# A graph network's second layer with a gather ring of 8 superchunks, and five experts' weights loaded while it runs

## The diff under test

The second layer uses the ring of 8 superchunks of the first, `G`, behind `xnT`, and no longer the ring of 16 over it. Its opening also waits for the first layer's sums. The memory of `xnT` then takes the weights of five experts of 1 MB each (`EARLY = 5`), which SyncE loads inside the layer, ahead of handing on superchunks 23, 47, 71, 95 and 119, and behind them the experts' bias. The other three experts' weights reach into the ring and are loaded after the last sum; these no longer wait for the last hidden layer but for the bias's split. The transfers of the slots get semaphores of their own.

```diff
@@ -31,8 +31,8 @@
 PAD_NODE = TILES * P - 1
 CHUNKS = -(-EDGES // P)
 ITEMS = SUPER + TILES - 1
-RING, RING2 = 8, 16
-RINGS = RING, RING2
+RING = 8
+EARLY = 5
 PACK = 4
 HEADS, HD = 8, 32
 HID, NE = 1024, 8
@@ -198,9 +198,7 @@
         big = sb("big", [P, XN + RING * SC * C])
         ringf, late = big[:, XN:], big[:, XN + (RING - PACK) * SC * C:]
         G = ringf.bitcast(F16).rearrange("p (r j c) -> p r j c", r=RING, j=SC)
-        G2 = big[:, 0:RING2 * SC * C].bitcast(F16).rearrange("p (r j c) -> p r j c", r=RING2, j=SC)
-        GS = G, G2
-        assert XN + (RING - PACK) * SC * C >= max(WD, RING2 * SC * C) and NE * C <= PACK * SC * C
+        assert XN + (RING - PACK) * SC * C >= WD and (EARLY + 1) * HJ * C <= XN
         S = sb("S", [P, NS, SC, P], F16)
         edges = sb("edges", [P, 2, SUPER * SC])
         dsti, dst = edges[:, 0, :].bitcast(I32), edges[:, 1, :]
@@ -279,7 +277,7 @@
         xnS, m_x1, m_o, zd = (parts[n] for n in ("xnS", "m_x1", "m_o", "zd"))
 
         bias_f = mbuf[0:3, 0:BIAS]
-        fbd_f, fbd_t = late[0:3, 0:NE * C], w2r[0:3].rearrange("p h c -> p (h c)").bitcast(BF16)
+        fbd_f, fbd_t = big[0:3, EARLY * HJ * C:(EARLY + 1) * HJ * C], w2r[0:3].rearrange("p h c -> p (h c)").bitcast(BF16)
         ek, rk, kb, eq, rq, qb = (abuf[:, n, :] for n in range(6))
         HT = abuf[:, 0:4, :].rearrange("p a b -> p (a b)").rearrange("p (j t) -> p j t", j=HJ)
         Hb = mbuf[:, 0:HID]
@@ -381,12 +379,12 @@
 
         def ring(layer, c):
 
-            return (layer * SUPER + 1 + c) % RINGS[layer]
+            return (layer * SUPER + 1 + c) % RING
 
         d_x = [sem(n) for n in ("d_x0_w", "d_x1_w2", "d_x2_wd", "d_x3", "d_x4", "d_x5", "d_x6")]
         d_w, d_w2, d_wd = d_x[:3]
         X_IN = 16 * GROUP
-        d_g = [sem(f"d_g{r}") for r in range(RING2)]
+        d_g = [sem(f"d_g{r}") for r in range(RING + RB_SLOTS)]
         d_edges, d_bias, d_ck, s_gb2, d_fbd = (sem(n) for n in ("d_edges", "d_bias", "d_ck", "s_gb2", "d_fbd"))
         d_xst = [sem(f"d_xst{n}") for n in range(2)]
         d_x0 = sem("d_x0")
@@ -668,11 +665,17 @@
                 k = layer * SP_CHUNKS + q
                 e.wait_ge(d_row[k % 2], ROW_BASE + 16 * P * (k // 2 + 1))
                 e.wait_ge(p_slot, SLOT_BASE + k + 1)
-                e.dma_start(GS[layer][:, ring(layer, c), chunks(c)[-1] % SC, :], stage[k % 2]).then_inc(d_placed, 16)
+                e.dma_start(G[:, ring(layer, c), chunks(c)[-1] % SC, :], stage[k % 2]).then_inc(d_placed, 16)
                 e.wait_ge(d_placed, PLACED_BASE + 16 * (k + 1))
+
+            def load_expert(k):
+                e.dma_start(wd[:, k:k + 1, :, :].rearrange("p a j c -> p (a j) c"),
+                            w["fwd"][k:k + 1].rearrange("a (j p) c -> p (a j) c", p=P)).then_inc(d_wd, 16)
 
             def relays(layer):
                 for c in range(SUPER):
+                    if layer == 1 and c % 24 == 23 and c // 24 < EARLY:
+                        load_expert(c // 24)
                     if by_row(c):
                         place_rows(layer, c // (SP_TURNS + 1) - 1, c)
                     relay(layer, c)
@@ -688,15 +691,15 @@
 
             PMB.wait(e, "w2", TILES - 1)
             VD.wait(e, "res", TILES + 1)
+            AX1.wait(e, "xT", TILES - 1)
             for a, b in loads2:
                 e.dma_start(a[:] if not isinstance(a, bass.AP) else a, b).then_inc(d_w2, 16)
 
             relays(1)
             e.wait_ge(s_sum, NS + 2 * ITEMS)
-            AG2.wait(e, "g1", TILES - 1)
-            for k in range(NE):
-                e.dma_start(wd[:, k:k + 1, :, :].rearrange("p a j c -> p (a j) c"),
-                            w["fwd"][k:k + 1].rearrange("a (j p) c -> p (a j) c", p=P)).then_inc(d_wd, 16)
+            e.wait_ge(s_fbd, 1)
+            for k in range(EARLY, NE):
+                load_expert(k)
             for u in range(OB_SLOTS):
                 e.wait_ge(d_out[u], 16 * (SLOTS // OB_SLOTS))
 
@@ -751,8 +754,9 @@
                     e.wait_ge(pe_norm, TILES)
                 else:
                     AX1.wait(e, "xT", TILES - 1)
+                    e.wait_ge(s_sum, NS + ITEMS)
                     for c in range(2):
-                        e.memset(G2[:, ring(1, c), len(chunks(c)):, :].bitcast(F32), 0.0).then_inc(p_setup, 1)
+                        e.memset(G[:, ring(1, c), len(chunks(c)):, :].bitcast(F32), 0.0).then_inc(p_setup, 1)
                     e.wait_ge(d_h, 3 * OPENED + 16 * TILES)
 
                 e.wait_ge(d_src, 16)
@@ -760,18 +764,18 @@
                     r = ring(layer, c)
                     if c == RING and layer == 0:
                         e.wait_ge(s_free, 1)
-                    if c >= RINGS[layer]:
-                        n, left = divmod(c - RINGS[layer], PACK)
+                    if c >= RING:
+                        n, left = divmod(c - RING, PACK)
                         if left == 0:
                             of = TILES - 1 - n
                             word = e.value_load(free_words[0:1, of:of + 1], min_val=0, max_val=(1 << 24) - 1)
                         held = within(e, (word >> (6 * left)) & 63, TILES - 1)
-                        e.wait_ge(s_sum, held + (c + NS + 1 - RINGS[layer] + layer * ITEMS))
+                        e.wait_ge(s_sum, held + (c + NS + 1 - RING + layer * ITEMS))
                         hold(e)
                     if by_row(c):
                         e.sem_inc(p_slot, 1)
                     for n in gathered(c):
-                        e.indirect_dma_start(GS[layer][:, r, n % SC, :], None, table,
+                        e.indirect_dma_start(G[:, r, n % SC, :], None, table,
                                              bass.IndirectOffsetOnAxis(ap=srcx[:, n:n + 1], axis=0)).then_inc(d_g[r], 16)
 
             e.wait_ge(d_store2, 16 * TILES)
@@ -1622,14 +1626,14 @@
 
             def add_item(walk, layer):
 
-                slot = within(e, walk.c % RINGS[layer], RINGS[layer] - 1)
+                slot = within(e, walk.c % RING, RING - 1)
                 e.wait_ge(s_ready, walk.c)
                 e.wait_ge(VI.sems["S"], walk.s)
                 for j in range(SC):
                     if layer == 0:
                         e.matmul(CNT[:, 0:1], S[:, walk.u, j, :], ones16[:, 0:1], start=False, stop=False,
                                  skip_group_check=True)
-                    ins = e.matmul(AGG[:], S[:, walk.u, j, :], GS[layer][:, bass.ds(slot, 1), j, :].rearrange("p a c -> p (a c)"),
+                    ins = e.matmul(AGG[:], S[:, walk.u, j, :], G[:, bass.ds(slot, 1), j, :].rearrange("p a c -> p (a c)"),
                                    start=False, stop=False, skip_group_check=True)
                 PI.done(ins, "sum")
```

More of the change, by code:

```diff
@@ L461, in build @@
         s_perm, s_fbd = sem("s_perm"), sem("s_fbd")
-        assert RING2 - RING == RB_SLOTS
         d_rb = d_g[RING:]
-        RB_BASE = [16 * sum(len(gathered(c)) for c in range(SUPER) if ring(1, c) == RING + u) for u in range(RB_SLOTS)]
+        RB_BASE = [0] * RB_SLOTS
         def landed(layer, c):
```

## The program it belongs to

```python
def _sage_conv(x, src, dst, Wl, bl, Wr):          # 6250 nodes, 100000 edges, 256 features
    msg = x[src]
    agg = jax.ops.segment_sum(msg, dst, num_segments=N_NODES)
    cnt = jax.ops.segment_sum(jnp.ones((src.shape[0],), dtype=x.dtype), dst, num_segments=N_NODES)
    mean = agg / jnp.maximum(cnt, 1.0)[:, None]
    return mean @ Wl.T + bl + x @ Wr.T
...
h = jax.nn.relu(_sage_conv(x, src, dst, W1l, b1, W1r))
out = _sage_conv(h, src, dst, W2l, b2, W2r)
...
# the layer of experts, on every node's row
H = jax.nn.gelu(xf @ W1 + b1, approximate=False)   # 256 -> 1024
probs = jax.nn.softmax((H @ Wg + bg) / TEMP, axis=-1)
assign = jnp.argmax(probs, axis=-1)
for e in range(Wd.shape[0]):                       # 8 experts, 1024 -> 256
    y = H @ Wd[e] + bd[e]
    sel = (assign == e)[:, None]
    out = out + jnp.where(sel, probs[:, e:e + 1] * y, 0.0)
...
xn = _layernorm(x, axis=-1)
x = x + _L0_gnn_ref(xn, ...) + _L0_mix_ref(xn[None], ...)[0]
x = x + _L0_ffn_ref(_layernorm(x, axis=-1)[None], ...)[0]
```

## The kernel as it stood

| | |
|---|---|
| time, median of 3 runs | 2381.49 us |
| profiled execution: its span | 2377.5 us |
| TensorE busy | 1899.3 us (80%) |
| GpSimd busy | 1683.3 us (71%) |
| VectorE busy | 1154.7 us (49%) |
| ScalarE busy | 545.1 us (23%) |
| gathers of the second layer (GpSimd) | 771, 731.7 us busy, 242.7 us idle before them |
| first and last work of the second layer's gathers | 1072.39 and 2037.59 us (2036.64 + 0.95) |

### One profiled run, no edit

One profiled execution on the slowest core, in us unless ns is written; L12 is line 12 of the kernel. 1 busy time (PEld: TensorE's weight loads), 2 busy tenths in 40 slices (PEclk: granted clock), 3 DMA queues, 4 the chain that ended last, 5 costly groups with the idle time before them and its releaser, 6 DMA issues.

```text
span 2377.5 us, 54521 instructions
## 1 busy us (share of the span) xinstructions
PE 1899.3 (80%) x9541; PEld 1171.1 (49%) x9542; DVE 1154.7 (49%) x3216; ACT 545.1 (23%) x1242; POOL 1683.3 (71%) x1781
## 2 busy tenths in 40 slices
PE   3799999888788888786899999987665553679998
PEld 2356555554455555552455555444332221358887
DVE  8545554434577777774655455553332221442222
ACT  6434444333222222221122222221110000101111
POOL 6777777777777777757777777777777777256663
PEclk9999999999789998897999999998876665779999
DMA  7444444444444444434454545554444343375552
GB/s 218 137 131 131 134 131 127 129 127 123 136 141 140 138 135 142 140 102 140 150 164 153 163 153 162 153 154 137 133 131 121 117 121 108 111 245 179 165 164 72
DMA packets 168270, 336.21 MB, mean 141 GB/s; under 512 B 43125, under 2 KB 102999, under 8 KB 168117
## 3 DMA queue, kind: packets, MB, share of 16 engines
q0 software_dynamic: 86560, 245.35, 35.7%
q10 hardware_dynamic: 42774, 58.38, 7.2%
q1 hardware_dynamic: 38786, 31.12, 4.4%
HBM read 274.01 MB, written 58.75 MB: 140 GB/s over the span
## 4 chain that ended last, share of the span: by engine, by line
PE 41%; POOL 20%; issue 15%; DVE 14%; DVEq 4%; DMA 2%; ACT 1%; POOLq 1%; SPq 1%; ACTq 1%
POOL big L774 20%; PE bank L593 14%; PE bank L1867 8%; PE bank L1632 8%; PE bank L1855 2%; PE bank L1638 2%; PE bank L1790 2%; DVEq L527 1%; PE bank L1662 1%; PE bank L1657 1%; DVE m_s L1105 1%; DVE res L1135 1%; DVE bank L1099 1%; DVE lnt L1107 1%; DMA big<-hh_d,edges 1%
## 5 line engine op out<-in xcount | busy, mean ns | idle before, releaser
L774 POOL DMA_INDIRECT big<-xh_d,edges x771 | 737.5, 957 | 240.4 <-issue 227.8
L774 POOL DMA_INDIRECT big<-hh_d,edges x771 | 731.7, 949 | 242.7 <-issue 227.1
L1632 PE MATMUL bank<-big,S 128*128 x1960 | 583.9, 424 | 228.1 <-SPq L645 190.4
L977 DVE SCALAR_TENSOR_TENSOR S<-edges,tv,bank 128x512 f16<-128x512 f32 x490 | 365.4, 747 | 440.7 <-PE bank L1632 256.7
L1632 PEld LDWEIGHTS bank<-big,S 128*128 128x128 f16 x1960 | 203.1, 104 | 513.3 <-issue 371.1
L1630 PE MATMUL bank<-ones,S 128*128 128x1 f16 x980 | 166.4, 170 | 74.0 <-DVE S L977 42.9
L593 PE MATMUL bank<-turned,x1T 128*128 128x512 f32 x392 | 194.9, 619 | 0.0
L1630 PEld LDWEIGHTS bank<-ones,S 128*128 128x128 f16 x980 | 96.2, 98 | 87.7 <-issue 45.6
L1556 ACT ACTIVATE x1T<-bank 128x256 f32<-128x256 f32 x49 | 18.8, 383 | 505.9 <-PE bank L1638 499.7
L1353 DVE SCALAR_TENSOR_TENSOR big<-bank,prob_s,res 128x256 f32<-128x256 f32 x56 | 27.1, 484 | 183.0 <-PE bank L1869 183.0
L783 POOL DMA_INDIRECT res<-hx_d,node_g x56 | 54.1, 967 | 77.0 <-DVEq L1325 58.9
(11 more groups left out here) (242 smaller groups left out, 2896.8 us busy)
## 6 DMA issues: line engine op xcount, KB each, us to landing
hx_d<-mbuf ACTq DMA_DIRECT2D x49, 512.0 KB
big<-xh_d,edges POOLq DMA_INDIRECT x771
big<-hh_d,edges POOLq DMA_INDIRECT x771
st<-xh_d SPq DMA_DIRECT2D x768, 1.0 KB
ik<-hh_d SPq DMA_DIRECT2D x768, 1.0 KB
ik<-xh_d SPq DMA_DIRECT2D x640, 1.0 KB
st<-hh_d SPq DMA_DIRECT2D x640, 1.0 KB
big<-in_fwd_dram SPq DMA_DIRECT2D x8, 1024.0 KB, 11.8
```

Source lines behind the costliest of these rows:

```text
L774: e.indirect_dma_start(GS[layer][:, r, n % SC, :], None, table, bass.IndirectOffsetOnAxis(ap=srcx[:, n:n + 1], axis=0)).then_inc(d_g[r], 16)
L977: VI.done(e.scalar_tensor_tensor(S[:, walk.u, :, :], dst[:, bass.ds(c * SC, SC)].unsqueeze(2).to_broadcast([P, SC, P]), tv[:, bass.ds(k, 1 ...
L1632: ins = e.matmul(AGG[:], S[:, walk.u, j, :], GS[layer][:, bass.ds(slot, 1), j, :].rearrange("p a c -> p (a c)"), start=False, stop=False, ...
```

## A guess before measuring

It took GpSimd's gather stream, not TensorE, to set the second layer's end. Sum: 2381.5 + 17 (hold) - 3 (tail) + 1 (load traffic) = about 2396 us, range 2386 to 2409 us.

## On the chip

The edit cost 0.75% of the run time.

The changed kernel takes 2398.22 us (median of 5 runs, 2396.08 to 2399.64) against 2381.49 us (5 runs, 2376.34 to 2383.8): a ratio of 1.0075, 95% interval 1.0062 to 1.0087, slower. (A ratio and its interval are estimated from the single runs; the quotient of these two medians is 1.0070.) The profiled spans are 2395.6 and 2377.5 us, 18.1 us apart.

The account below looks back on a forecast made before the run.

Parts of the forecast that it names:

- GpSimd's stream sets the layer's end: Second layer: GpSimd's 771 gathers, one per 1.25 us without waiting, set the end, not TensorE; early delay is never made up.
- the lag was about 10.5 superchunks at 1400 us, to be held for 17 us: Second layer: TensorE 10.5 superchunks behind GpSimd at 1400 us; 8 buffers don't hold that, making GpSimd's stream about 17 us later.
- the upper pace of 5.5 us a superchunk: Hold in the second layer: 3.5 more superchunks to be summed by TensorE at 4.2 to 5.5 us each.
- Where the holds come: Second layer, reckoned at 1400 us: the next gather waits until 3.5 more superchunks are summed, about 17 us.
- TensorE isn't starved where the ring is full: Second layer, during GpSimd's hold: TensorE itself isn't starved, as the ring stays full.
- the tail gains 3 us: After the last sum: first gather of hidden rows, 6.27 us after a queue full of weights, gets about 3 us shorter.
- the early loads cost 1 us: Inside the second layer: the loads' traffic falls on DMA engines half busy and may cost a microsecond.
- The two small terms, -3 and +1: In the forecast sum: -3 us for the shorter gather of hidden rows, +1 us for the early loads' traffic.

## Looking back

### Why the prediction was right in its size, and where it was wrong

The forecast was 2396 us, slower by about 15, and 2398.22 us was measured. **The main cause is the one forecast: the second layer's gather ring of 8 superchunks is shallower than TensorE's largest lag behind GpSimd, and GpSimd's gather stream, which has no slack, carries each hold to the end.** With the ring of 8 in its new place, and all weights loaded after the layer as before, the kernel took 2397.0 us against 2377.47 on the same chip; the ratio is 1.0078, and 1.0075 with the full change. With the old layout and a ring of 10 it took 2385.02 us, and with 12 it took 2378.61.

- **That GpSimd's stream sets the layer's end.** Right. Outside the holds it issues a gather each 1.25 us from first to last. From first to last gather the layer took 965.50 us before, 965.43 with 12 buffers, 975.49 with 10 and 985.62 with 8, and what follows the last gather stays between 337 and 340.5 us.
- **That the lag was about 10.5 superchunks at 1400 us, to be held for 17 us.** Right in size: nine waits on TensorE's sums came to 18.4 us beyond the issue gap. The lag was worked out from counts of gathers, items and ended tiles. The runs bracket the largest lag independently: 10 buffers still cost 10.3 us of hold and 12 cost none. By the gathers' pace 18.4 / 4.94 is 3.7 superchunks over 8, so a depth of about 11.7 is needed. Superchunk by superchunk, by the starts of the gathers and the modelled ends of the sums in the trace of the kernel before, the same comes out. The superchunk 12 back was always summed, at the closest 2.7 us ahead. The one 11 back was up to 2.3 us late, the one 10 back 7.3 us and the one 8 back 16.4 us. In two other traces without holds, of the ring of 12 and of the kernel with five experts never loaded, the one 8 back was up to 17.3 and 18.9 us late, so 18.4 us lies within what executions differ by. One figure of the step had no row behind it: the upper pace of 5.5 us a superchunk, where the counts up to 1400 us give 328 / 57 = 5.8.
- **Where the holds come.** Wrong: the lag was counted at one moment, 1400 us, and the hold was worked out from there, with TensorE's faster pace behind that point in the sum. The holds came between 1168 and 1337 us, because a ring of 8 can't let the lag grow past 8 on its way to 10.5. In the trace of the kernel before, the lag at a superchunk's start is on average 6.9 superchunks from 1150 to 1200 us, 8.3 in the next 50 us, then 9.1 and 9.8, and at most 11. The first two holds, at 1169 and 1182 us, come while the average is still under 8, because TensorE sums in bursts, with a tile's hidden layer, transposes and logits between. The longest hold shows such a gap: GpSimd stood from 1217.4 to 1221.11 us, TensorE ran logits until 1218.8 us and began the next sums at 1219.27 us. After 1337 us the delays already taken were enough, and nothing was left to wait for at 1400 us. The sum came out because the holds together are worth the largest excess, wherever they fall.
- **That TensorE isn't starved where the ring is full.** Right: it is busy for 47 to 48 of each 50 us in both kernels between 1200 and 1300 us.
- **That the tail gains 3 us, from a gather of hidden rows that had stood behind the weights.** Wrong, in the reading of the row. That gather took 6.27 us before, 6.45 after the change, 6.31 with the ring of 8 and all eight loads late, and 6.21 with the ring of 16 and five experts never loaded; this last kernel took 2376.81 us against 2377.47. The weights had landed before. The last of the eight loads was issued at 2085.3 us, and none took over 12.0 us, so they were in by 2097.3 us; the DMA engines then stood still before the hidden rows came. The kernel before by stretch, all engines' busy time, clock, DMA share and GB/s:

```profile
2098.00:2099.00 1.00, 0.00 (x0) 0.00 (x0) 0.96 (x2) 0.00 (x0) 0.69 (x2) 0.50 0.00 0
2099.00:2102.00 3.00, 0.00 (x0) 0.00 (x0) 1.20 (x6) 0.00 (x0) 1.86 (x2) 0.50 0.79 250
2102.00:2104.00 2.00, 0.98 (x5) 1.01 (x6) 0.00 (x0) 0.00 (x0) 0.25 (x1) 0.50 1.00 367
```

  The row is also not the first gather but the second of three that GpSimd issues back to back (start us, us busy, then the idle time before and its releaser):

```profile
2097.73 0.94 POOL L783 DMA_INDIRECT res<-hx_d,node_g  x1 [58.90 <-DVEq L1325]
2098.98 0.94 POOL L783 DMA_INDIRECT res<-hx_d,node_g  x1 [0.30 <-issue]
2100.23 0.94 POOL L783 DMA_INDIRECT res<-hx_d,node_g  x1 [0.30 <-issue]
```

  What fills the 6 us is most likely these gathers themselves: each is 128 rows of 5 KB, the three are 1.97 MB, and an estimate at the 367 GB/s of the last row above is 5.4 us for them. That was read from the trace and not tried with fewer gathers, so it isn't shown. The Trainium skill, "DMA: Bandwidth & Descriptors", section "Anatomy of one DMA — SWDGE (gpsimd) path", gives such a transfer about 2.0 us and its bytes at 436 GB/s; taken as one transfer, the three give an estimate of 6.5 us. From the first start, 2097.73 us, to the landing of the second, 2105.25 us, the trace of the kernel before has 7.5 us, with the starts spread over 2.5 us, so it is a microsecond longer than this estimate.
- **That the early loads cost 1 us.** Not seen, and too small for the runs to tell. The full change and the ring of 8 with all loads late have the same ratio within their intervals, and the same 985.6 us from first to last gather. The gathers' busy time is 732.9 us with the early loads and 731.2 to 731.7 in the five traces without. But in the first layer, where no expert is loaded, it is also highest in that trace, 739.4 us against 736.8 to 737.9.

The sum is closer than its terms, and that is luck. The hold was put at 17 us, where the waits were 18.4 and the stream grew by 20.1. The two small terms, -3 and +1, took another 2 us off that the traces don't show. Both errors point the same way. The profiled executions are 18.1 us apart all the same, and not over 20, because in the changed kernel's the gathers began 2.5 us earlier. No term had that, and the traces don't tie it to the change: the gathers begin between 1069.4 and 1072.4 us over the six traces, and earliest with the ring of 16 and five experts never loaded.

### What to carry to other kernels

A ring between a steady producer and a bursty consumer needs room for the largest momentary lag: count what each has done up to several points in time, not one, add a buffer or so for the bursts, and look for waits over the issue gap. Below that depth every missing buffer costs what the producer takes to fill one, if the producer has no slack (here a ring of 8 cost 10.1 us more than one of 10, for two superchunks of 4.94 us). Above it buffers are free memory, here four of sixteen. The margin of 12 buffers is thin, though: in three traces without holds the superchunk 12 back was summed 2.7, 1.8 and 0.1 us ahead. Before a load is moved out of a window, check when it lands against when the engines first stand still: here it had landed before it was needed, so hiding it could pay nothing.

### What the runs showed of the hardware

- A transfer's long row in the chain need not be a queue behind others: the second gather of hidden rows took 6.16 to 6.51 us from its start to its landing in all six traces, whether 8 or 3 MB of weights had gone ahead of it in the window after the layer. The Trainium skill, "Perfetto Trace Analysis", section "DMA Instruction — SWDGE (GPSIMD)", says that the profiled end of such an instruction is that of writing descriptors and not of moving data; the traces agree, with 0.94 us busy on GpSimd for each of these gathers and 6 us to landing.
- A weight load of 1 MB inside the layer landed in 5.6 to 8.2 us beside the gathers, and eight back to back after it in 6.6 to 12.0 us each, and GpSimd issued its gathers at the same pace with the loads inside the layer (951 against 949 ns).
